# Rotary turn ahead of the transposes, one projection matmul pair per tile, contiguous score operands, and 20 instead of 16 weight chunks decoded on TensorE

### What is the reference?

```python
# attention, x = layernorm(x)
q, k, v = x @ Wq.T + bq, x @ Wk.T + bk, x @ Wv.T + bv      # split into heads of 32
q = q * cos + rotate_half(q) * sin                        # rotary turn, cos and sin by position
k = k * cos + rotate_half(k) * sin
def features(x):
    x = x / max(norm(x), 1e-6)
    p = x @ R.T                                           # R is 16 x 32
    return concat([sin(p), cos(p)]) / sqrt(32)
kv = einsum('bhsf,bhsd->bsfd', features(k), v)            # sum over the heads of one token
out = einsum('bhsf,bsfd->bhsd', features(q), kv) @ Wo.T + bo
# second block: two linear layers with smoothed int8 quantization and a gate between them
# third block, weights of 1376 x 512 given as indices 0..15 into a table of 16 numbers
gate, up = x @ lut[gate_idx].T, x @ lut[up_idx].T
out = (silu(gate) * up) @ lut[down_idx].T
```

### Which lines change?

Of the 33 chunks 20 are decoded on TensorE and 13 by select. The diagonals leave the storage of the down weights for a third of the select buffer, so the array of the even candidates has one buffer where it had two; the one-hot indices are staged in another buffer, and ScalarE instead of VectorE narrows them to float16. The rotary turn is done before the transpose: VectorE multiplies by cos, GpSimd multiplies the swapped halves by a signed sin in two instructions, VectorE adds the two, normalizes and transposes, and one projection is left of two. The features are written in the order of the token within the group, so that the score matmuls read contiguous columns. The bias and quarter operands are filled up with zeros to 128 rows. The loads at the start come in another order (table, first indices, then x), and MERGE is another order of the steps. Cut to its core:

```diff
-ONEHOT = 16
+ONEHOT = 20
...
 GROUPS = 4
+SETUP_P = 5
 DOWN_PIECES = ((0, 4), (4, 8), (8, OC))
 
 MERGE = (
-    "eeeAAdAeAeeAAAAAAAAAwAdAeeeeddAAdAmdeemdAmmmeeeeAmmmAAmmedemdeemAeeddeemmAmmmAAmedemdemdemmemeAAeemwemedAmmmee"
...
+    "mdwmmemmeemdememmemdedmdmmmemeemeeewedweeddwededdweBewedBBeddBeewdBdwwddeewBBwBBBewedwBBBeeedddwdBwBweeeBnBdew"
...
     for m in range(TILES):
-        for kind in ("qkv", "evict", "length", "rot"):
+        for kind in ("qkv", "evict", "length", "turned", "rot"):
...
 def decode_steps():
     for k in range(PICKED):
-        for kind in ("even", "pick1", "odd", "pick2", "masks", "high", "low"):
+        for kind in ("pick1", "odd", "pick2", "masks", "high", "low", "even"):
             yield kind, k, 0
...
-        bias_h = sb("bias_h", [2, NQKV + D], F16)
-        ones2 = sb("ones2", [2, P], F16)
+        bias_h = sb("bias_h", [P, NQKV + D], F16)
+        ones2 = sb("ones2", [P, P], F16)
...
-        quarter_h = sb("quarter_h", [1, P], F16)
+        quarter_h = sb("quarter_h", [P, P], F16)
...
-        sq = qcos
+        sq = qT
...
         dec = sb("dec", [P, 3 * 4 * DEC], F32)
-        dec_even = dec[:, 0:8 * DEC].rearrange("p (a e n) -> p a e n", a=2, e=4)
-        dec_odd = dec[:, 8 * DEC:12 * DEC].rearrange("p (e n) -> p e n", e=4)
+        dec_even, dec_odd = (dec[:, 4 * DEC * a:4 * DEC * (a + 1)].rearrange("p (e n) -> p e n", e=4) for a in range(2))
+        diag = [dec[:, (8 + 2 * a) * DEC:(10 + 2 * a) * DEC].bitcast(F16).rearrange("p (v n) -> p v n", v=LUT) for a in range(2)]
...
-        diag = [down[:, 2048 + 1024 * a:3072 + 1024 * a].bitcast(F16).rearrange("p (v n) -> p v n", v=LUT) for a in range(2)]
-        onehot_raw = down[:, 4096:5120].bitcast(I32).rearrange("p (a n) -> p a n", a=2)
-        onehot_src = down[:, 5120:5632].bitcast(F16).rearrange("p (a n) -> p a n", a=2)
+        onehot_raw = sil[:].bitcast(I32)
...
         turn_psum = fbf[:, 1024:1024 + NQK]
+        turn_rows = turn_psum.rearrange("p (x t) -> p t x", t=T8)
+        feat_rows = feat.rearrange("p (t x) -> p t x", t=T8)
...
+        def half(a, i):
+            return heads(a)[:, :, E * i:E * i + E]
+
+        def half_row(table, m, i):
+            return table[:, m, E * i:E * i + E].unsqueeze(1).broadcast_to([P, HQK, E])
...
             def start():
+                sp.dma_start(lut_sb[:], lut.rearrange("(a n) -> a n", a=1).broadcast_to([P, LUT])).then_inc(lut_in, 16)
+                load_idx(0)
+                load_onehot_idx(0)
                 for m in range(TILES):
                     sp.dma_start(xa[:, m, :], xperm[0, P * m:P * m + P, :]).then_inc(x_in[m], 16)
-                sp.dma_start(lut_sb[:], lut.rearrange("(a n) -> a n", a=1).broadcast_to([P, LUT])).then_inc(lut_in, 16)
                 sp.dma_start(id32[:], ident).then_inc(id_in, 16)
-                load_onehot_idx(0)
-                load_onehot_idx(1)
-                load_idx(0)
-                load_idx(1)
...
+                load_onehot_idx(1)
+                load_idx(1)
+                sp.dma_start(rc_sb[:], rmat).then_inc(r_in, 16)
...
@@ -451,6 +456,7 @@
                 elif kind == "side":
                     if b == 1:
                         sp.wait_ge(dec_lo, PICKED)
+                        sp.wait_ge(onehot_used, GROUPS * ONEHOT)
                     elif b:
...
-                elif kind == "rot":
-                    pool.wait_ge(qT_ready, n)
-                    if n > 1:
-                        pool.wait_ge(turn_ready, n - 1)
-                    nc.gpsimd.tensor_tensor(heads(qsin), heads(qT), sin_sb[:, m, :].unsqueeze(1).broadcast_to([P, HQK, DH]),
-                                            ALU.mult).then_inc(qsin_ready, 1)
+                elif kind == "turned":
+                    pool.wait_ge(q_ready, n)
+                    if n == 1:
+                        pool.wait_ge(const_in, 16 * 6)
+                    else:
+                        pool.wait_ge(rot_ready, n - 1)
+                    for a in range(2):
+                        last = nc.gpsimd.tensor_tensor(half(qsin, a), half(q, 1 - a), half_row(sin_sb, m, a), ALU.mult)
+                    last.then_inc(qsin_ready, 1)
...
@@ -561,10 +573,10 @@
                     return
                 _, _, rows, w = dec_target(k)
                 act.wait_ge(low_ready, k + 1)
-                if k >= 2:
-                    act.wait_ge(dec_lo, k - 1)
+                if k:
+                    act.wait_ge(dec_lo, k)
                 for e in range(4):
-                    nc.scalar.activation(dec_even[0:rows, k % 2, e, 0:w], dec_low[0:rows, k % 2, 0:w], ACT.Identity,
+                    nc.scalar.activation(dec_even[0:rows, e, 0:w], dec_low[0:rows, k % 2, 0:w], ACT.Identity,
                                          scale=lut_d[0:rows, 2 * e:2 * e + 1],
                                          bias=lut_sb[0:rows, 4 * e:4 * e + 1]).then_inc(even_ready, 1)
...
                 act.wait_ge(picked, 3 * k + 3)
                 if k + ONEHOT == GU_CHUNKS:
-                    act.wait_ge(onehot_used, GROUPS * ONEHOT)
-                    act.wait_ge(setup_v, 8)
-                nc.scalar.activation(dh, like(k, dec_even[0:rows, k % 2, 0, 0:w]), ACT.Copy).then_inc(dec_hi, 1)
+                    act.wait_ge(setup_v, 7)
+                nc.scalar.activation(dh, like(k, dec_even[0:rows, 0, 0:w]), ACT.Copy).then_inc(dec_hi, 1)
...
@@ -617,6 +628,11 @@
                     odd_pairs(b + 1)
                 elif kind == "high":
                     high(b)
+                elif kind == "compact":
+                    act.wait_ge(onehot_idx[b % 2], 16 * (b // 2 + 1))
+                    if b:
+                        act.wait_ge(onehot_ready, GROUPS * b)
+                    nc.scalar.activation(onehot_src[:], low_half(onehot_raw[:, b % 2, :]), ACT.Copy).then_inc(compact_ready, 1)
...
                 elif kind == "whole":
                     act.wait_ge(turn_ready, n)
-                    nc.scalar.activation(feat, turn_psum, ACT.Copy, bias=MAGIC).then_inc(whole_ready, 1)
+                    nc.scalar.activation(feat_rows, turn_rows, ACT.Copy, bias=MAGIC).then_inc(whole_ready, 1)
...
@@ -652,6 +668,7 @@
                 elif kind == "norm2":
                     if b == 1:
                         act.wait_ge(dec_lo, PICKED)
+                        act.wait_ge(onehot_used, GROUPS * ONEHOT)
...
-                elif kind == "compact":
-                    dve.wait_ge(onehot_idx[b % 2], 16 * (b // 2 + 1))
-                    V.tensor_copy(onehot_src[:, b % 2, :], low_half(onehot_raw[:, b % 2, :])).then_inc(compact_ready, 1)
-                    dve.wait_ge(compact_ready, b + 1)
                 elif kind == "onehot":
                     g = GROUPS * b + m
+                    if m == 0:
+                        dve.wait_ge(compact_ready, b + 1)
                     if g >= 2:
                         dve.wait_ge(onehot_used, g - 1)
                     for v in range(4):
-                        last = V.tensor_scalar(onehots[:, 4 * (g % 2) + v, :], onehot_src[:, b % 2, :], float(4 * m + v), None,
+                        last = V.tensor_scalar(onehots[:, 4 * (g % 2) + v, :], onehot_src[:], float(4 * m + v), None,
                                                ALU.is_equal)
                     last.then_inc(onehot_ready, 1)
...
-                elif kind == "pick1":
-                    pick(b, 0)
                 elif kind == "pick2":
                     pick(b, 1)
                     pick(b, 2)
                 elif kind == "masks":
                     masks(b + 1)
-                    low(b + 2)
+                elif kind == "pick1":
+                    pick(b, 0)
+                    low(b + 1)
...
+                elif kind == "turned":
+                    dve.wait_ge(q_ready, n)
+                    V.tensor_tensor(heads(qcos), heads(q), cos_sb[:, m, :].unsqueeze(1).broadcast_to([P, HQK, DH]),
+                                    ALU.mult).then_inc(qcos_ready, 1)
                 elif kind == "rot":
-                    dve.wait_ge(q_ready, n)
+                    dve.wait_ge(qsin_ready, n)
+                    dve.wait_ge(qcos_ready, n)
+                    V.tensor_tensor(qcos, qcos, qsin, ALU.add).then_inc(rot_ready, 1)
                     dve.wait_ge(rn_ready, n)
-                    V.tensor_tensor(heads(q), heads(q), rn[:].unsqueeze(2).broadcast_to([P, HQK, DH]), ALU.mult).then_inc(qn_ready, 1)
+                    dve.wait_ge(rot_ready, n)
+                    V.tensor_tensor(heads(qcos), heads(qcos), rn[:].unsqueeze(2).broadcast_to([P, HQK, DH]),
+                                    ALU.mult).then_inc(qn_ready, 1)
                     dve.wait_ge(qn_ready, n)
-                    if n > 1:
-                        dve.wait_ge(qsin_ready, n - 1)
-                    V.transpose(qT, q).then_inc(qT_ready, 1)
-                    dve.wait_ge(qT_ready, n)
```

(84 more changed lines are left out.)

2 lines of the change are left out of this document (removed).

### Where does the old version spend its time?

The page is one execution under the profiler, slowest core; times in us unless marked ns, Lnnn a source line. Parts: engine busy times, 40 slices in busy tenths (PEclk is TensorE's granted clock), DMA queues, the critical chain, the costliest instruction groups (busy, mean ns, idle before and its releaser), DMA issues.

```text
span 889.8 us, 13401 instructions
## 1 busy us (share of the span) xinstructions
PE 807.1 (91%) x5520; PEld 402.3 (45%) x5520; DVE 556.8 (63%) x1042; ACT 335.5 (38%) x534; POOL 182.3 (20%) x103
## 2 busy tenths in 40 slices
PE   1789999979997258999999999999999999999988
PEld 0344444434444134454555545455554454544443
DVE  4856588997888988867546657656654644631110
ACT  4443235654335877444322224423320322222210
POOL 0033330023002020223333102344400121102210
PEclk9999999999999558999999999999999999999999
DMA  8211113331212200222212242020234000230011
GB/s 263 95 42 34 34 43 98 104 84 47 49 25 73 83 24 22 95 95 60 60 49 83 82 158 83 12 60 13 60 108 166 13 24 25 83 106 1 1 36 59
DMA packets 58155, 58.95 MB, mean 66 GB/s; under 512 B 21257, under 2 KB 36234, under 8 KB 58094
## 3 DMA queue, kind: packets, MB, share of 16 engines
q1 hardware_dynamic: 58094, 58.10, 21.3%
HBM read 43.41 MB, written 14.68 MB: 65 GB/s over the span
## 4 chain that ended last, share of the span: by engine, by line
PE 82%; DVE 11%; ACT 2%; issue 2%; DMA 1%; POOL 1%; SPq 0%; POOLq 0%; DVEq 0%; ACTq 0%
PE cb L978 33%; PE fb L978 18%; PE cb L999 11%; PE fb L1041 3%; PE fb L1033 3%; DVE dec L761 3%; PE fb L1034 2%; PE qb L1106 2%; PE qb L1088 2%; PE fb L1050 2%; PE fb L1022 1%; DVE x3T L817 1%; PE qb L983 1%; PE qb L1073 1%; PE fb L1032 1%
## 5 line engine op out<-in xcount | busy, mean ns | idle before, releaser
L999 PE MATMUL cb<-x3T,down 128*128 128x512 f16 x512 | 123.3, 397 | 31.8 <-DVE x3T L817 26.5
L978 PE MATMUL cb<-down,hT 128*128 128x512 f16 (+1 forms) x462 | 103.5, 379 | 2.7 <-POOL hT L536 2.7
L523 POOL TENSOR_TENSOR rn<-rn,mhalf 128x24 f32<-128x24 f32 x16 | 67.3, 4204 | 171.1 <-DVE rn L847 171.0
L978 PE MATMUL cb<-x3T,gate_h 128*128 128x512 f16 (+1 forms) x312 | 95.0, 387 | 7.0 <-DVE x3T L953 6.0
L999 PEld LDWEIGHTS cb<-x3T,down 128*128 128x128 f16 x512 | 50.0, 101 | 97.5 <-issue 33.5
L536 POOL TENSOR_TENSOR hT<-sil,hT 128x512 f16<-128x512 f32 (+1 forms) x44 | 53.2, 1208 | 199.0 <-ACT hT L606 199.0
L978 PE MATMUL cb<-x3T,up_h 128*128 128x512 f16 (+1 forms) x312 | 92.9, 379 | 0.0
L978 PE MATMUL fb<-wqkv_h,xnT 128*128 128x512 f16 x256 | 83.6, 388 | 0.0
L761 DVE COPY_PREDICATED dec<-dec_mask,dec 128x2048 f32<-128x2048 uint16 (+8 forms) x51 | 74.3, 1456 | 0.7
L978 PEld LDWEIGHTS cb<-down,hT 128*128 128x128 f16 (+1 forms) x462 | 44.8, 98 | 55.4 <-POOL hT L536 3.2
L817 DVE TENSOR_SCALAR x3T<-down 128x512 f16<-128x512 f16 x256 | 57.0, 290 | 7.7 <-PE cb L999 7.4
(11 more groups left out here) (164 smaller groups left out, 1268.1 us busy)
## 6 DMA issues: line engine op xcount, KB each, us to landing
xa<-xperm SPq DMA_DIRECT2D x16, 256.0 KB, 3.2
xa<-xnat SPq DMA_DIRECT2D x4, 1024.0 KB, 5.2
x_dram<-xa SPq DMA_DIRECT2D x16, 256.0 KB, 2.2
sil<-x_dram SPq DMA_DIRECT2D x16, 256.0 KB, 2.7
out<-sil SPq DMA_DIRECT2D x16, 256.0 KB, 2.0
dec<-sideT SPq DMA_DIRECT2D x3, 1024.0 KB, 5.5
dec<-side SPq DMA_DIRECT2D x3, 1024.0 KB, 5.0
dec<-x_dram SPq DMA_DIRECT2D x3, 1024.0 KB, 5.2
```

Source lines behind the costliest of these rows:

```text
L523: nc.gpsimd.tensor_tensor(rn[:], rn[:], mhalf[:], ALU.pow).then_inc(rn_ready, 1)
L978: last = T.matmul(dst, a, b, start=start and n == 1, stop=stop and n == total)
L999: last = T.matmul(cb[:, a, :], diag[a][:, 4 * m + v, :], onehots[:, 4 * (g % 2) + v, :], start=m + v == 0, stop=4 * m + v == LUT - 1)
```

### What were the times without the change?

| what | before |
|---|---|
| median of three runs | 890.96 us |
| profiled execution, its own time | 891.64 us |
| profiled execution, span | 889.8 us |
| TensorE (PE) busy | 807.1 us (91%) |
| VectorE (DVE) busy | 556.8 us (63%) |
| ScalarE (ACT) busy | 335.5 us (38%) |
| GpSimd (POOL) busy | 182.3 us (20%) |
| mean granted TensorE clock | 0.965 of full |
| chain that ended last | PE 82%, DVE 11%, ACT 2%, issue 2% |

### What was expected?

The prediction took TensorE to bound the kernel: 890 us less 6 of TensorE work, 20 of idle time and 2 for the clock, about 862, plus 3 for the single even buffer, gave 865 us, 8 times in 10 between 845 and 888.

### Did it help?

| | before | after |
|---|---|---|
| median | 890.55 us (888.21 to 891.46, 4 runs) | 849.56 us (848.65 to 850.48, 4 runs) |
| span of the profiled execution (its own time after: 850.35 us) | 889.8 us | 848.6 us |
| TensorE busy / without work | 807.1 / 82.7 us | 775.5 / 73.1 us |
| VectorE busy | 556.8 us | 545.0 us |
| ScalarE busy | 335.5 us | 324.3 us |

A forecast was written before the change was run, and what follows sets the result against it.

The forecast's parts named there:

- the attention: On TensorE, the second projection's 26.7 us removed and 10 us saved on score matmuls, 36.7 us together.
- the decode, with all that it brings: Four more chunks' 31 us on TensorE, less 20 us idle and 2 us clock, plus 3 us single buffer: 12 us.
- the scores: Score matmuls on TensorE read contiguous columns like the mix matmuls: 10 us of the 14 between 33.9 and 19.7.
- the second projection: On TensorE, its 64 matmuls go, saving 26.7 us.
- The four chunks more: Four more chunks decoded on TensorE add 128 matmuls at 0.241 us, 31 us.
- a clock that falls less: TensorE's granted clock, 0.90 and 0.65 in the 100 us around 300 us, falls less, giving 2 us.
- VectorE's work: First 350 us: loses 17.5 us of copies, gains 18.6 us of masks and adds; nets roughly 10 us less.
- The hole around 300 us: TensorE's 36 us without work there, while VectorE is busy with select decode, should close by about 20 us.
- The risk named: Longer decode keeps the idle stretch as wide, 31 us of new matmuls outweigh score savings: about 898 us; slower, chance 0.08.

### Why was the prediction right, and where its sum was not?

The direction and the range were right: 865 us was forecast, with 845 to 888, and 849.6 us measured. The sum behind it was right only in part. It gave the attention 36.7 us and charged the decode, with all that it brings, 12 us; the kernel with the attention part alone gained 39.6 us, and the decode and its order cost nothing that shows. That the attention's 36.7 us came so near is partly luck: two of its parts, the scores and the second projection, were put about 8 us too high together (36.7 against 28.8 us when made alone), and the third, 17.6 us, was left out.

**Main cause.** The kernel is faster because TensorE has less to do in the attention, on all 16 tiles. With only the attention part of the change, and the decode as it was, the kernel took 851.6 us, 39.6 of the 41 us. Its three parts alone gave 17.6 us (bias and quarter operands filled up to 128 rows), 15.8 us (contiguous score operands) and 13.0 us (turn ahead of the transposes, one projection). The step to 20 chunks with its new order brought 2.0 us by the medians, no difference beyond the intervals (0.9544 against 0.9564).

**The missed term: rows filled up with zeros.** The prediction gave this part nothing, and it is the largest. Each of the five matmuls a tile with one or two rows (two for the bias of q, k and v, two for the quarter, one for the output bias) held TensorE up by about 0.2 us between full ones, 5 x 0.2 x 16 = 16 us; filled up alone they gave 17.6 us. Busy time and mean hid it: the group of the bias matmuls has 396 ns each before and 386 after. The distance from start to start shows 0.31 and 0.32 us against 0.215, and the idle time of the load path before the weight loads of the five fell from 48.5 to 20.0 us. Both could be read from the trace of before.

**The scores.** The prediction took 10 of the 14 us between the score group (33.9 us) and the mix group (19.7 us). The 64 matmuls of a tile went from 2.12 to 1.10 us, 16.3 us in all, and the kernel with this part alone got 15.8. The comparison with a twin of the same shape was the right one and could have been taken whole.

**The second projection.** The prediction took its group's 26.7 us. From start to start the two matmul pairs of a tile took 0.86 and 0.43 us at full rate, so 1.29 x 16 = 20.6 us were there; TensorE's work fell by 19.6 us when this part was made alone, and the kernel gained 13.0 by the medians, 10.3 in the profiled execution, in which TensorE stood 9.3 us more. VectorE there has one add a tile more (18.1 us) and waits 22.2 us for GpSimd, and TensorE's waits for one-hot masks rose by 4.6 us; that the adds are behind all of the 9.3 us is argued from these waits and not shown.

**The four chunks more.** The prediction had 31 us for 128 one-hot matmuls at 0.241 us, and this was about right: their group grew by 33.3 us, from 123.3 to 156.6 (at the full-rate distance of 0.215 us 128 would be 27.5 us). Too small was the 2 us for a clock that falls less. Against the kernel with the attention part alone, TensorE's other work fell by 9.4 us (628.3 to 618.9) at a mean granted clock of 0.982 in place of 0.964, so that its busy time rose by 22.6 us and not by 32. From 250 to 350 us 24 matmuls of the gate took 520 ns each in that kernel, and 379 ns in the kernel after. How much of the 9.4 us is the clock was not separated.

**VectorE's work.** The prediction let VectorE lose 17.5 us of predicated copies, gain 18.6 us of masks and about 1 us of adds a tile, and come out some 10 us lighter in the first 350 us. Over the whole span the copies fell by 18.0 us, the masks rose by 13.1 us (they overlap, so that 256 of them had 57.0 us at a mean of 290 ns), the adds are 16.2 us, and VectorE's work fell by 11.8 us in all. In the first 350 us it rose from 278.9 to 289.1 us; more of the kernel's steps lie there now, so that this does not test the 10 us.

**The hole around 300 us.** The prediction let it close by 20 us, and it closed by 26.5: TensorE was without work for 35.9 us of the stretch from 250 to 350 us before and for 9.4 us after, and it is the one-hot matmuls that fill it (45.3 us there, before 18.1). What failed is to count that as a gain on the whole. Between 50 and 250 us the idle time rose from 11.4 us to 27.8. The number of chunks is not the reason: by 250 us 448 one-hot matmuls had run after and 432 before. With the attention part alone the idle time there is 19.4 us; with the new order but 16 chunks it is 26.9 us. So about half came with the attention, and the rest with the new order, the one even buffer or the narrowing on ScalarE, which were not separated. The waits for masks in this stretch rose from 6.7 to 18.5 us, in the whole span from 26.5 to 40.4. The idle time as a whole fell by 9.6 us only. Against the kernel with the attention part alone, which has 99.0 us without work, the rest of the change gives 25.9 us of idle time back and costs 22.6 us of work: nearly a draw.

**The risk named** was that the decode would get longer and the hole stay, with 898 us. That did not happen in this order, but it is near: 20 chunks in the old order, with the first four select chunks' steps replaced at their places, took 962.9 us, and 16 chunks in the new order, with the last four one-hot chunks' steps replaced, 891.7 us. In both the select decode ends late: its last predicated copy starts at 464.0 and at 367.7 us, in the kernel after at 328.5 (before 367.1). So the number of chunks and the order of the steps belong together, and in these two kernels neither gained anything by itself. Both also have the change's one even buffer and its narrowing on ScalarE; how much of their loss comes from these and how much from the places that the replaced steps got was not separated, and a fresh order for 16 chunks was not tried.

### What carries over to other kernels?

Read a full engine's work from the distance between starts in the timeline, not from a group's busy time or mean: it shows small gaps at changes of form that these do not show. Fill a bias or constant operand of a few rows up with zeros when it stands between full matmuls, and, where the data allow it, let a vector engine and not TensorE do the strided access. When TensorE's work is taken away ahead of a stretch that another engine sets, expect part of it back as idle time: here three parts gave 46.4 us one by one and 39.6 together.

### What did the runs show of the hardware?

- A float16 matmul with 1 or 2 rows among matmuls of 128 rows starts 0.31 to 0.32 us after the one ahead, holds the next back by 0.31 to 0.32 us and its weights are not loaded ahead; with 128 rows all starts are 0.215 us apart and the weights are loaded one matmul ahead. Filling up the rows cost TensorE nothing that shows; whether the gap is the missing load ahead or something else at the change was not separated.
- Float32 matmuls of 32 x 32 weights and 64 columns took 2.12 us for 64 when both operands had a step of 8 elements, and 1.10 us when contiguous; the mean of one went from 295 to 216 ns. The Trainium skill, in SBUF — State Buffer, under "Door 1: The DMA port swizzle", speaks of 16-byte lines in SBUF and of a penalty for each access that goes to a new line; a step of 8 float32 does so at every element, and the score matmuls agree with it. ScalarE and VectorE, which now read PSUM with that step and write the features contiguously, show no penalty (814 ns before and with this part alone, 951 to 952 ns).
- The granted clock from 300 to 350 us was 0.65 of full before, 0.63 to 0.80 in the four kernels with the old decode, 0.58 with 16 chunks in the new order, and 1.00 where the hole was closed. From 300 to 310 us of before, when TensorE ran no matmul, it was 0.50, the lower level of 1.2 GHz. So the hole cost its idle time and slower matmuls behind it: after the wait that ended at 328.95 us the first eight matmuls of the gate's high half took 625 ns each, and eight of the same shape from 337.81 us on 379 ns.
